# 286 added TensorE products without a reader, placed at waits of a graph network kernel

## The diff under test

A helper `keep_awake(n, bank)` issues n products of the same 128x128 and 128x512 parts of `adj`, each into a PSUM bank that nothing reads before it is written again. In the order of the program the calls issue 12, 54, 20, 38, 14, 20, 32, 7, 4, 66, 11 and 8 products; the 20 stand in a function that runs twice, and 38 and 32 in another. One wait is added ahead of the 20, on an evacuation count. The other engines' programs stay as they are.

```diff
--- before.py
+++ after.py
@@ -1482,8 +1482,14 @@
                 with pe.Fori(0, NT - 1) as t:
                     degrees(t)
                 degrees(NT - 1, NC - P * (NT - 1)).then_inc(s["all_deg"], 1)
+            def keep_awake(n, bank=0):
+
+                for _ in range(n):
+                    mm(ps[:, bank, :], adj[:, 0, P:2 * P], adj[:, 0, 512:1024], start=True, stop=True)
+
             pe.wait_ge(s["adj_i"], 1)
             pe.wait_ge(s["g_evac"], NPAIR + 2)
+            keep_awake(12)
 
             def spmm(i, q, gi, hview, midway=None):
 
@@ -1574,9 +1580,12 @@
                     spmm(i, q, 1, H3)
                     if q % 2 == 0:
                         third_group(i, q // 2)
+                pe.wait_ge(s["spmm_evac"], UNIT0[i] + 7)
+                keep_awake(20, 2 * (UNIT0[i] % 2))
                 feature_blocks(i, 3, rows, m, wv)
 
             def folded(i, rows, m, F):
+                keep_awake(38 if i == 1 else 32)
                 pe.wait_ge(s["fold_t"], i)
                 pe.wait_ge(*((s["w2_in"], 16) if i == 1 else (s["w3_in"], 64)))
                 pe.wait_ge(s["fe_evac"], FE0[i] + 8 * m)
@@ -1595,8 +1604,10 @@
                         ins = mm(ps[:, 4 + t % 4, 0:F], lhs, wreg[0:rows, mi * F:(mi + 1) * F], start=(mi == 0), stop=(mi == m - 1))
                     ins.then_inc(s["cv_done"], 1)
 
+            keep_awake(54)
             feature_conv(1, R2, M2, wreg[:, :].rearrange("p (g f) -> p g f", g=3))
             folded(1, R2, M2, C3)
+            keep_awake(14)
             feature_conv(2, R3, M3, wreg[:, 720:1152].rearrange("p (g f) -> p g f", g=3))
             folded(2, R3, M3, C)
 
@@ -1616,7 +1627,9 @@
                         meanwhile()
                 node_tiles(i, 3, wv)
 
+            keep_awake(7)
             node_conv(3, comb[0:C2P, :])
+            keep_awake(4)
             bn_sums(1, hY, Hf1, C, s["nq_evac"], 4)
 
             def self_product(layer, wv):
@@ -1643,8 +1656,10 @@
                         ins = mm(ps[:, 6 + k % 2, C * t:C * t + C], turned(k)[:, t * P:t * P + P], wv, start=True, stop=True)
                     ins.then_inc(s["self_done"], 1)
 
+            keep_awake(66)
             pe.wait_ge(s["adj_noi"], 1)
             node_conv(4, wreg[0:C2P, C:2 * C], lambda: self_product(0, wreg[0:C, 0:C]))
+            keep_awake(11)
             node_conv(5, wreg[0:C2P, 4 * C:5 * C], lambda: self_product(1, wreg[0:C, 3 * C:4 * C]))
 
             pe.wait_ge(s["nq_evac"], 12)
@@ -1687,6 +1702,7 @@
             for k in range(4):
                 ins = nc.tensor.transpose(ps[0:NB, 7, P * k:P * k + P], zf[:, :, k], wreg[:, 288:416])
             ins.then_inc(s["z_turned"], 1)
+            keep_awake(8)
             node_conv(7, comb[0:C2P, :])
 
             def scatter(b, par, first=False, last=False):
```

## What the kernel has to compute

```python
def gcn_conv(x, W, b, src, dst, n):
    h = x @ W
    ...
    norm = dinv[s] * dinv[d]
    out = segment_sum(h[s] * norm[:, None], d, num_segments=n)
    return out + b
...
h = relu(batchnorm(gcn_conv(h, W_in, b_in, ...), g_in, be_in))          # 48 -> 144
h = batchnorm(relu(gcn_conv(h, Wc1, bc1, ...) + te1), g1, be1)          # 144 -> 432
h = batchnorm(relu(gcn_conv(h, Wc2, bc2, ...) + te2), g2, be2)          # 432 -> 144
x = x + relu(batchnorm(gcn_conv(h, W_out, b_out, ...), g_out, be_out))  # 144 -> 48
h = maximum(layernorm(x), 0)
...     # two mean-aggregating layers (x @ W_self + h_neigh @ W_neigh + b)
...     # two rounds of x = segment_sum(w[:, None] * x[c], r)
...     # gated messages: segment_sum(gate * h[dst] * (cw * mj), src), layer norm
```

## Where the time went without the edit

| what | value |
| --- | --- |
| median of three runs | 1745.39 us |
| the profiled execution, its own time | 1752.3 us |
| its span, first to last instruction | 1750.5 us |
| TensorE busy | 1456.3 us, 83% of the span |
| mean granted TensorE clock | 0.914 of full speed |
| idle of TensorE ahead of the work at 367.40 us | 6.47 us |
| at 612.42 us (wait for a weight load) | 9.64 us |
| at 656.90 us | 4.12 us |
| at 775.84 us (wait for a weight load) | 8.52 us |
| at 803.00 us | 2.22 us |
| at 949.40 us | 3.08 us |

### Its profile

The page is one execution under the profiler, slowest core; times in us unless marked ns, Lnnn a source line. Parts: engine busy times, 40 slices in busy tenths (PEclk is TensorE's granted clock), DMA queues, the critical chain, the costliest instruction groups (busy, mean ns, idle before and its releaser), DMA issues.

```text
span 1750.5 us, 30063 instructions
## 1 busy us (share of the span) xinstructions
PE 1456.3 (83%) x8781; PEld 924.3 (53%) x8781; DVE 1108.5 (63%) x3298; ACT 574.6 (33%) x956; POOL 937.1 (54%) x1273
## 2 busy tenths in 40 slices
PE   5999999977899679969778979946988888888874
PEld 3555555456445275547656767633554444444443
DVE  5999999843534525652332372446988888787876
ACT  1444444321211101101001063214655555555551
POOL 0322222477777777767770000047777777777770
PEclk9999999978899889967669788977999999999997
DMA  4211111210111250111000000036333333333340
GB/s 107 63 59 58 58 58 58 63 12 2 35 42 42 71 135 21 31 46 23 2 3 2 1 1 22 1 75 84 94 90 88 87 89 87 88 86 89 86 102 14
DMA packets 127184, 95.12 MB, mean 54 GB/s; under 512 B 54454, under 2 KB 112851, under 8 KB 126995
## 3 DMA queue, kind: packets, MB, share of 16 engines
q1 hardware_dynamic: 97858, 69.58, 14.2%
q0 software_dynamic: 27648, 24.55, 7.4%
q10 hardware_dynamic: 1608, 0.06, 0.1%
HBM read 72.98 MB, written 21.13 MB: 54 GB/s over the span
## 4 chain that ended last, share of the span: by engine, by line
PE 46%; POOL 21%; DVE 13%; issue 10%; DMA 4%; ACT 3%; POOLq 2%; DVEq 0%; ACTq 0%; SPq 0%
POOL adj L578 20%; PE ps L1501 18%; PE ps L1553 6%; DVE H L677 5%; PE ps L1396 3%; PE ps L1699 2%; PE ps L1595 2%; PE ps L1679 2%; PE ps L1527 2%; PE ps L1402 2%; PE ps L1609 2%; PE ps L1425 2%; POOLq L522 2%; DVE H L678 1%; ACT adj L1312 1%
## 5 line engine op out<-in xcount | busy, mean ns | idle before, releaser
L1699 PE MATMUL ps<-adj 128*128 128x392 f16 x2496 | 438.1, 333 | 82.5 <-DVE adj L1101 82.5
L555 POOL DMA_INDIRECT zst<-in_node_type,zix x416 | 415.2, 998 | 156.8 <-issue 131.1
L578 POOL DMA_INDIRECT adj<-hv_nodes,H x416 | 407.1, 979 | 131.7 <-issue 125.6
L1699 PEld LDWEIGHTS ps<-adj 128*128 128x128 f16 x2496 | 238.0, 99 | 254.2 <-DVE adj L1101 83.8
L1501 PE MATMUL ps<-adj,H 128*96 128x384 f16 (+3 forms) x1800 | 323.7, 343 | 48.7 <-ACT H L1249 48.7
L1501 PEld LDWEIGHTS ps<-adj,H 128*96 128x96 f16 (+1 forms) x1800 | 207.8, 117 | 158.8 <-issue 59.3
L677 DVE TENSOR_SCALAR H<-dinv_q,big 128x400 f16<-128x400 f16 x784 | 199.6, 314 | 28.2 <-PE ps L1396 27.8
L1396 PE MATMUL ps<-H 128*128 128x400 f16 x784 | 163.0, 340 | 21.5 <-DVE H L678 20.4
L524 POOL COPY big<-big 128x12 f32 x196 | 31.2, 197 | 224.5 <-DVE H L678 179.7
L1396 PEld LDWEIGHTS ps<-H 128*128 128x128 f16 x784 | 81.3, 117 | 106.3 <-issue 60.6
L1192 ACT ACTIVATE adj<-ps 128x400 f32 (+1 forms) x196 | 98.7, 504 | 114.0 <-PE ps L1396 110.3
(11 more groups left out here) (305 smaller groups left out, 1964.2 us busy)
## 6 DMA issues: line engine op xcount, KB each, us to landing
adj<-type_src_rows SPq DMA_DIRECT2D x104, 119.0 KB
adj<-gate_edges SPq DMA_DIRECT2D x104, 96.0 KB
S<-in_edge_attr SPq DMA_DIRECT2D x104, 80.0 KB
zst<-in_node_type,zix POOLq DMA_INDIRECT x416
adj<-hv_nodes,H POOLq DMA_INDIRECT x416
S<-relu SPq DMA_DIRECT2D x24, 216.0 KB
gate_edges<-big SPq DMA_DIRECT2D x26, 192.0 KB
gate_edges<-S SPq DMA_DIRECT2D x26, 192.0 KB, 2.0
```

Of the source, the lines that this page charges most:

```text
L555: g.indirect_dma_start(out=zst[:, j % 2, k:k + 1], out_offset=None, in_=d["node_type"][:, None], in_offset=bass.IndirectOffsetOnAxis(ap=zi ...
L578: g.indirect_dma_start(out=lh[:, b % LB, k, :], out_offset=None, in_=HV_d, in_offset=bass.IndirectOffsetOnAxis(ap=ldst[:, c:c + 1], axis=0 ...
L1699: ins = mm(ps[:, 2 * g_ + c, 0:SH], mst[:, par, k, 2 * FW * g_:2 * FW * (g_ + 1), :].rearrange("p m a -> p (m a)"), ohn[:, par, k, c * SH: ...
```

## Measured

The edit saved 0.91% of the run time.

| | before | after |
| --- | --- | --- |
| median of five runs, us | 1743.89 (1742.39 to 1746.34) | 1727.06 (1724.58 to 1732.98) |
| ratio, 95% interval | | 0.9909 (0.9887 to 0.9931) |
| span of the profiled execution, us | 1750.5 | 1725.1 |
| TensorE busy, us | 1456.3 | 1494.3 |
| mean granted TensorE clock | 0.914 | 0.945 |

The account below looks back on a forecast made before the run. The prediction took the chain of waits, mostly through TensorE between 360 and 1,165 us, to bound the kernel. Gains at the waits, less 2.5 us for overruns, summed to 23 us: 1,722 us expected, between 1,711 and 1,738.

Parts of the forecast that it names:

- the stretch is on the path to the end: Between 360 and 1,165 us the chain of waits runs mostly through TensorE, so finishing earlier there moves the end.
- no other engine gives the gain back: Of the 23 us gained on TensorE, none is given back by another engine.
- products starting after long waits lose about 2.7 and 2.5 us: After 14.05 us idle, 100 products lose 2.7 us; after 16.02 us idle, 50 products lose 2.5 us.
- the added products fit into the waits: In TensorE's waits, nearly all fit at full clock; from low clock, 54 and 66 overrun by 0.5 and 1.1 us.
- The way to a slower kernel: Added products never raise the clock: 125 us against some 80 idle, 46 us overruns, end near 1,791; slower had chance 0.06.
- The last feature block of the second feature convolution: 16 products after 5.70 us idle take 10.68 us where 6.25 was expected at full clock: 4.4 us to gain.
- The second folded stage: Wide products in the wait ahead hold the clock, gaining 2.5 us; the ring of DMA loads keeps part.
- six large starts: Three large starts gain 2.5, 2.7 and 2.5 us; those at 657, 949 and 1,117 us gain 1.5, 2 and 2.
- The other places: Another last feature block 1.5 us, first folded stage 2, start at 803 us 1, sums before 867 us 1.

## Review

### Why the prediction was right, and where its sum was off

The prediction was 1,722 us (1,711 to 1,738) with 23 us of gain; measured were 1727.06 us and 16.8 us. The main cause is shown: TensorE no longer sits idle through the long waits, so its granted clock stays at or returns to 1.00 before the real products begin. After a wait of 14 us for ScalarE, 100 products took 16.41 us at a granted clock of 1.00; with the same 286 instructions made 16 columns wide instead of 512, they took 19.16 us at 0.85. The kernel with these narrow products took 1743.64 us against 1744.18 before, ratio 1.000 (0.999 to 1.001): the gain is gone with the activity, and a shift of the program or the added wait has no part in it that this interval (1.7 us) would show.

The mechanism, point by point. That the stretch is on the path to the end, and that no other engine gives the gain back, held: the last product ahead of the final stage ended at 1134.34 us, against 1158.92 before and 1151.36 with the narrow products. The final stage behind it took 590.8 us, and 587.3 to 591.6 in the other five traces. That products starting after long waits lose about 2.7 and 2.5 us held: 100 took 16.41 instead of 19.08 us, 50 took 8.30 instead of 10.79. That the added products fit into the waits held for the two largest: 54 took 11.83 and 66 took 15.81 us, below the 14.5 and 17.1 forecast, since the granted clock was 1.00 in the first of these stretches and 0.91 in the second. It did not hold for the 7, which took 3.19 us in a wait of 2.2, nor for the last 8, which took 3.37 us in a wait of 2.7. The way to a slower kernel, products that never raise the clock and overrun by 46 us, did not come about.

Two terms of the sum failed.

- The last feature block of the second feature convolution (16 products of `feature_blocks`) was booked with 4.4 us: 10.68 us at low clock against 6.25 scaled from the earlier blocks. From the start of that block to the next stage, the kernel before took 19.21 us in its profiled execution. It was 16.27 us with the narrow products, and 16.50 with the added products left only ahead of the six large starts (the first products with the adjacency matrix after a wait). Neither of the two has wide products ahead of this block; the whole change, which has them, took 16.37. The block itself ran at a granted clock of 0.57 in the execution before, and at 0.81 and 0.79 in these two. At full clock it lasts 7.69 us and not 6.25, since it waits for ScalarE's evacuation (1.25 us), and at 0.81 it lasts 7.69 us too: a partly lowered clock is hidden there. The 10.68 was one execution's clock, and the term is about 0.
- The second folded stage (the second run of `folded`, with 100 small products of 72 rows by 48 columns in f32) was booked with 2.5 us, as if the clock raised ahead of it were kept. The 32 added products did run at 1.00, and the 4 small products right behind them took 0.62 us instead of 1.06. But the 100 behind those ran at 0.50 from their start, whatever came ahead: 24.48 us with the 32 products, 22.89 without, 23.20 before. With these 32 and the 7 behind them taken out, the kernel took 1727.5 us, within the spread of the whole change (1724.58 to 1732.98). The term is about 0.

The kernel before, in its profiled execution (the block of 16 starts at 756.63 us):

```profile
775.84 1.06 PE L1584 MATMUL ps<-wreg,H 72*128 72x48 f32 x4 [8.52 <-DMA wreg<-in_be_out]
777.57 23.20 PE L1595 MATMUL ps<-wreg,S 72*128 72x48 f32 x100 [0.68 <-DVE wreg L930]
```

Together these are 6.9 us too much, and the sum missed by 6.2. That the two figures are so near is partly luck, since the rest did not come out term by term. The six large starts were booked with 13.2 us less overruns of up to 2.5; with only their products the kernel took 1735.5 us against 1744.18 (ratio 0.9952), a gain of 8.4 to 8.7. The other places, without the two failed terms, were booked with 5.5 us; with only their products the kernel took 1738.08 us (0.9958), a gain of 6.1 to 7.3. The ratios multiply to 0.9910, the whole change's 0.9909.

The two misses have different roots. The second is a step of the mechanism: a high clock at the start of a stage was taken to last through its small products. The first is a size read from a single execution. The profiled execution of before took 1752.3 us where 16 timed runs of the kernel took 1742.3 to 1747.3. The same 50 products in the same program after the same 2.25 us wait took 8.26 us in one execution, at a granted clock of 0.79, and 6.59 in another, at 1.00. The Trainium skill, TensorE: Matmul & The Clock Gate, section "What's actually happening", says that the window of the monitor which sets this clock runs freely and does not restart with a kernel, so that the moment at which the clock changes moves from run to run. The traces agree that it moves, as those 50 products show.

What stays open: why 165 of the products, those ahead of the large starts, brought 8.4 us where their six starts, read from the trace with the narrow products and that of the change, show about 12. In the one trace of that kernel a block of 48 products further on took 25.60 us at a granted clock of 0.76, instead of 21.3 at 0.92, and these 4.2 us would close the gap. The 11 added products took 4.23 us there instead of 2.54. Whether the slow block recurs in every execution of that kernel, because the earlier starts moved it, or was chance was not tried. The whole change has 20 wide products ahead of this block, and there it took 20.1 us.

### What to carry to other kernels

Where a long wait for another engine stands ahead of dense products on the critical path, wide products without a reader can pay: 286 of them, 38 us more of work, brought 16.8 us. Size them by the wait (0.22 us each here at full clock), leave them out ahead of small products that run at the low clock anyway (here 39 of the 286, for which no gain showed), and test the idea with the same instructions made narrow. Take the size of a clock loss from several executions, because one trace can be off by 2 to 4 us at a place, as 8.26 against 6.59 us and 10.68 against 7.69 were here.

### What the runs showed of the hardware

TensorE can be busy without a break and still run at half clock. The 100 products of 72 rows by 48 columns in f32 kept it busy for 22.69 of 22.70 us, at a granted clock of 0.50 throughout, 0.229 us each. In the same window the weight loads, which overlap the products, took 22.04 us. The 100 products of 384 columns in f16, as busy (16.20 of 16.20 us) with 9.52 us of weight loads, ran at 1.00 in the whole change. Whether the weight loads have to do with the low clock was not tried.

The Trainium skill, TensorE: Matmul & The Clock Gate, section "What's actually happening", has the fast state follow from sustained busy time. By that alone these 100 products would have sped up; the measurement differs, and it decides: the busy time of the profile did not foretell the clock here.
